# Graph attention over four layers: rows' steps beside the masks, 16-bit triangles, and VectorE's weights of layers 0 and 3 in a PSUM bank

## The edit

The rows' steps and the ends of rows are placed one to a mask instead of two to three masks, the loads of x follow them, and the stores of the first six rows of the table go between the mask loads. The classes are told after mask 13 instead of 11, and the places found ahead of the rows ended with mask 14. The second half of the weights and the vectors are loaded behind mask 1, and ScalarE doubles the weights after mask 2 instead of 1. GpSimd makes the triangles directly in 16 bits, and VectorE's five casts are gone. In layers 0 and 3 VectorE writes the weights of its own slots to PSUM bank 7, with one product of its own, and multiplies the rows by them from there; ScalarE's weights stay in SBUF.

```diff
 NV = 32
 INFO_PARTS = [(0, 7), (7, 12), (12, NT)]
-RANKED_AFTER = 11
-RANK_STEP = 9
-ROWS_ENDED = {5: [0], 6: [1], 8: [2], 9: [3], 10: [4], 11: [5, 6], 12: [7, 8], 13: [9, 10], 14: [11, 12],
-              15: [13, 14, 15]}
-STEPS_WITH = {3: [0], 4: [1], 6: [2], 7: [3], 9: [4], 10: [5], 12: [6], 13: [7], 15: [8]}
-X_WITH = {0: [0], 1: [1], 3: [2], 4: [3], 6: [4], 7: [5], 9: [6], 10: [7], 12: [8], 13: [9],
-          15: [10, 11, 12, 13, 14, 15]}
+RANKED_AFTER = 13
+RANK_STEP = 11
+ROWS_ENDED = {4: [0], 5: [1], 6: [2], 7: [3], 8: [4], 9: [5], 10: [6], 11: [7], 12: [8], 13: [9], 14: [10, 11],
+              15: [12, 13, 14, 15]}
+STEPS_WITH = {3: [0], 4: [1], 5: [2], 6: [3], 7: [4], 8: [5], 9: [6], 10: [7], 11: [8], 12: [9], 13: [10], 15: [11]}
+X_WITH = {0: [0], 1: [1], 2: [2], 3: [3], 5: [4], 6: [5], 7: [6], 8: [7], 9: [8], 10: [9], 11: [10], 12: [11],
+          13: [12, 13], 15: [14, 15]}
+STORED_WITH = {10: 0, 11: 1, 12: 2, 13: 3, 14: 4, 15: 5}
 def program(nc, x, adj, L0_W, L0_a, L0_gamma, L0_beta, L1_Wh, L1_bh, L1_Wo, L1_bo, L1_gamma, L1_beta,
...
         ranked = take(N // 2).bitcast(F16)
         codes = take(N // 2).bitcast(F16)
         later = take(4 * E // 2).bitcast(F16).rearrange("p (q s) -> p q s", q=4)
-        triangle = take(2 * E).rearrange("p (i s) -> p i s", i=2)
+        standing = take(E)
         before, ones16 = (take(P // 2).bitcast(F16) for _ in range(2))
         onehot = take(E // 2).bitcast(F16)
         counts = take(E // 2).bitcast(F16)
...
-            def load_vectors():
-            for c in range(NT):
-                if c >= 3:
-                    sp.wait_ge(mask_made, c - 2)
-                sp.dma_start(adjt[:, c % 3, :], ADJ[:, c, :]).then_inc(adj_loaded[c % 3], 16)
-                if c == 2:
-                    load_weights(sp, 1)
-                if c == 3:
-                    load_vectors()
-                for t in X_WITH.get(c, []):
-                    sp.dma_start(XH[t][:, 0:E].rearrange("p (b d) -> p b d", b=B),
-                                 x[:, t * P:(t + 1) * P, :].rearrange("b n d -> n b d")).then_inc(x_in[t // 2], 16)
...
-            for t in range(NT):
+            def load_vectors():
+            for c in range(NT):
+                if c >= 3:
+                    sp.wait_ge(mask_made, c - 2)
+                sp.dma_start(adjt[:, c % 3, :], ADJ[:, c, :]).then_inc(adj_loaded[c % 3], 16)
+                if c == 1:
+                    load_weights(sp, 1)
+                    load_vectors()
+                for t in X_WITH.get(c, []):
+                    sp.dma_start(XH[t][:, 0:E].rearrange("p (b d) -> p b d", b=B),
+                                 x[:, t * P:(t + 1) * P, :].rearrange("b n d -> n b d")).then_inc(x_in[t // 2], 16)
+                if c in STORED_WITH:
+                    store_halves(0, STORED_WITH[c])
+            for t in range(max(STORED_WITH.values()) + 1, NT):
...
                 pool.memset(w[:, :, :, :], 0.0).then_inc(consts_made, 1)
+            pool.memset(ones16, 1.0).then_inc(triangle_made, 1)
+
             def make_triangle(q):
-                t = triangle[:, q % 2, 0:P if q == 4 else E]
-                if q >= 2:
-                    pool.wait_ge(triangle_cast, q)
+                t = before if q == 4 else later[:, q, :]
                 pool.memset(t, 1.0).then_inc(consts_made, 1)
                 pool.wait_ge(consts_made, 10 + q + 1)
                 pool.affine_select(out=t, in_=t, compare_op=ALU.is_gt, fill=0.0, base=0 if q == 4 else -P * q,
...
             for c in range(NT):
                 make_mask(c)
-                if c == 1:
+                if c == 2:
                     double_weights()
                     double_products()
                 for s in STEPS_WITH.get(c, []):
...
             def find_ranks():
-                pe.wait_ge(triangle_cast, 6)
+                pe.wait_ge(triangle_made, 6)
                 pe.wait_ge(onehot_made, 1)
                 for q in range(4):
                     mm = pe.matmul(bank(BACK_BANK)[:, q * P:(q + 1) * P], onehot[:, q * P:(q + 1) * P], ones16,
...
             dve.wait_ge(ident_made, 3)
             dve.wait_ge(iota_made, 3)
-            tell(dve.tensor_copy(ones16, ones), triangle_cast, 1)
             run(dve.tensor_copy(codes, codei))
             run(dve.tensor_copy(classes, classi))
...
             def find_places():
                 dve.wait_ge(rank_summed, 1)
-                earlier = triangle[:, 0, :]
-                tell(dve.tensor_tensor(earlier, bank(BACK_BANK), onehot, ALU.mult), rank_taken, 1)
-                run(dve.tensor_reduce(rank, earlier.rearrange("p (v t) -> p t v", v=NV), AX.X, ALU.add))
+                tell(dve.tensor_tensor(standing, bank(BACK_BANK), onehot, ALU.mult), rank_taken, 1)
+                run(dve.tensor_reduce(rank, standing.rearrange("p (v t) -> p t v", v=NV), AX.X, ALU.add))
                 run(dve.tensor_scalar(place, rank, float(P * PLACE_OF[0]), None, ALU.add))
                 for r in range(1, NT):
                     further = PLACE_OF[r] - PLACE_OF[r - 1] - 1
...
                 run(dve.max(lists[:, c, 8:16], cand[:, 1, :]))
                 if c == 3:
                     make_terms()
-                if 2 <= c < 7:
-                    q = c - 2
-                    dve.wait_ge(triangle_made, q + 1)
-                    tell(dve.tensor_copy(before if q == 4 else later[:, q, :], triangle[:, q % 2, 0:P if q == 4 else E]),
-                         triangle_cast, q + 2)
                 if c == 7:
                     for xi, (lo, hi) in zip(XI, ((0, 7), (7, NT))):
                         run(dve.tensor_copy(xi[:, :, NI - 1].bitcast(I32), iot[:, lo:hi]))
...
                         run(dve.tensor_copy(xi[:, :, 2:2 + NL].bitcast(I32), lists[:, lo:hi, :]))
                         tell(dve.tensor_scalar(xi[:, :, 3 + NL:2 + 2 * NL], valid[:, lo:hi, 0:NL - 1], -NEG, NEG,
                                                ALU.mult, ALU.add), lists_made, part + 1)
+                if c == RANKED_AFTER + 1:
+                    find_places()
                 for t in ROWS_ENDED.get(c, []):
                     end_row(t)
-                if c == RANKED_AFTER:
-                    find_places()
             find_caps()
             dve.wait_ge(own_cleared, NT)
             run(dve.tensor_reduce(diag, own_bits, AX.X, ALU.add))
...
                         tell(dve.tensor_tensor(S, S, top.unsqueeze(2).to_broadcast([P, nh, K, B]), ALU.subtract),
                              scored, NT * u + t + 1)
+
+                def kept_in_bank(n):
+
+                    return bank(7)[:, 0:n * B].rearrange("p (k b) -> p k b", k=n)
+
                 def divide(u, t):
                     if 0 <= t < NT:
...
                         dve.wait_ge(exped, NT * u + t + 1)
                         run(dve.tensor_reduce(total, S.rearrange("p h k b -> p h b k"), AX.X, ALU.add))
                         run(dve.reciprocal(total, total))
+                        if UNITS[u]["add"]:
+                            n = K - act_part(u, K)
+                            run(dve.tensor_tensor(kept_in_bank(n), S[:, 0, 0:n, :], total.to_broadcast([P, n, B]), ALU.mult))
+                            K, S = K - n, S[:, :, n:K, :]
                         tell(dve.tensor_tensor(S, S, total.unsqueeze(2).to_broadcast([P, nh, K, B]), ALU.mult),
                              normed, NT * u + t + 1)
...
                     if 0 <= t < NT:
                         n = SLOTS[t] - act_part(u, SLOTS[t])
                         v = rows_of(u, t)[:, 0:n, :].rearrange("p k (b c) -> p k b c", b=B)[:, :, :, 0:D]
-                        tell(dve.tensor_tensor(v, v, scores(u, t)[:, 0, 0:n, :].unsqueeze(3).to_broadcast([P, n, B, D]),
+                        tell(dve.tensor_tensor(v, v, kept_in_bank(n).unsqueeze(3).to_broadcast([P, n, B, D]),
                                                ALU.mult), dve_weighed, NT * (u // 4) + t + 1)
                 def multiply(u, t, h, k, n):
```

More of the change, by code:

```diff
@@ L315, in program @@
         triangle_made = sem("triangle_made")
-        triangle_cast = sem("triangle_cast")
         onehot_made = sem("onehot_made")
@@ L567, in _, with store_halves @@
         def _(sp):
+            def store_halves(l, t):
+                if 0 <= t < NT:
+                    for q in range(2):
+                        m = 2 * (NT * (l // 3) + t) + q
+                        to = tabs[0] if l == 0 else owns[4]
+                        sp.wait_ge(half_staged, m + 1)
+                        sp.dma_start(to[t * P:(t + 1) * P, q * 4 * RW:(q + 1) * 4 * RW], nstage[:, m % NPS, :])\
+                          .then_inc(half_stored[m % NPS], 16)
             def load_vectors():
```

## What the kernel has to compute

```python
# x (8, 2048, 64) f32; adj (2048, 2048) int32, sparse (about 5 entries a row), symmetric, with its diagonal
# each layer: h = relu(layernorm(x)); x = x + layer(h); layer 0, and layer 3 like it:
Wh = einsum('bnf,fo->bno', h, W)
e = leaky_relu((Wh @ a[:F] + swap(Wh @ a[F:])) / dk, 0.2)        # layer 3 has no dk
attention = softmax(where(adj > 0, e, NEG_INF), axis=2)
h_prime = einsum('bij,bjo->bio', attention, Wh)
out = elu(gamma * (h_prime - mean) * rsqrt(var + eps) + beta + h)   # layer 3: relu(h_prime)
# layer 1: four heads of h h^T attention, Wo, a second attention, layer norm
# layer 2: attention of X Wq and X Wk over X Wv
```

## Baseline

| what | measured |
| --- | --- |
| median of 3 runs | 1507.19 us (1502.43 to 1507.68) |
| profiled execution | 1503.3 us, its span 1501.5 us |
| PE (TensorE) busy | 957.7 us, 64% |
| DVE (VectorE) busy | 1192.3 us, 79% |
| ACT (ScalarE) busy | 855.3 us, 57% |
| POOL (GpSimd) busy | 1006.1 us, 67% |
| DMA, mean | 135 GB/s |
| mean granted TensorE clock | 0.822 |

### Profiler output for the unedited kernel

One profiled execution on the slowest core, in us unless ns is written; L12 is line 12 of the kernel. 1 busy time (PEld: TensorE's weight loads), 2 busy tenths in 40 slices (PEclk: granted clock), 3 DMA queues, 4 the chain that ended last, 5 costly groups with the idle time before them and its releaser, 6 DMA issues. The chain is left out here.

```text
span 1501.5 us, 16950 instructions
## 1 busy us (share of the span) xinstructions
PE 957.7 (64%) x4663; PEld 669.8 (45%) x4663; DVE 1192.3 (79%) x1526; ACT 855.3 (57%) x2899; POOL 1006.1 (67%) x982
## 2 busy tenths in 40 slices
PE   2467455661698876488899966575716547645672
PEld 1245122221587765487788822231206547632230
DVE  4978468985999999999999168999868999846361
ACT  4666235566376564366787736678965557642220
POOL 3314688834887885398787377887667887558881
PEclk9788677875899997799999987777757768878786
DMA  7847877523132331102111054533145555267566
GB/s 241 273 114 290 286 229 228 178 78 140 56 93 78 110 109 29 36 29 78 50 50 36 29 182 133 161 93 118 58 151 157 169 147 150 87 205 213 167 201 156
DMA packets 108294, 202.19 MB, mean 135 GB/s; under 512 B 48320, under 2 KB 56800, under 8 KB 106144
## 3 DMA queue, kind: packets, MB, share of 16 engines
q0 software_dynamic: 38384, 128.36, 27.9%
q1 hardware_dynamic: 68840, 72.46, 15.0%
q10 hardware_dynamic: 968, 0.21, 0.1%
HBM read 149.97 MB, written 55.21 MB: 137 GB/s over the span
## 5 line engine op out<-in xcount | busy, mean ns | idle before, releaser
L805 POOL TENSOR_TENSOR big<-big 128x512 f32<-128x512 f32 x373 | 376.4, 1040 | 122.2 <-DVE big L1866 108.0
L1091 ACT ACTIVATE big<-big 128x64 f32<-128x64 f32 x1496 | 370.9, 339 | 146.5 <-DVE big L1866 138.3
L1909 DVE TENSOR_REDUCE big<-big 128x32 f32<-128x2048 f32 (+4 forms) x126 | 297.6, 2362 | 4.4
L1446 PE MATMUL PS<-big,ident 128*128 128x512 f32 x348 | 194.4, 720 | 135.6 <-DVE big L1893 67.9
L1465 PE MATMUL PS<-ident,big 128*128 128x128 f32 x1740 | 227.2, 290 | 43.0 <-POOL big L805 35.2
L1465 PEld LDWEIGHTS PS<-ident,big 128*128 128x128 f32 x1740 | 213.7, 152 | 53.2 <-issue 25.9
L1901 DVE TENSOR_TENSOR big<-big,PS 128x2048 f32<-128x2048 f32 (+4 forms) x84 | 198.5, 2363 | 17.6 <-PE PS L1477 14.4
L778 POOL DMA_INDIRECT big<-tab,SI x142 | 176.4, 1242 | 46.5 <-issue 44.9
L1446 PEld LDWEIGHTS PS<-big,ident 128*128 128x128 f32 x348 | 78.1, 232 | 250.1 <-issue 223.2
L778 POOL DMA_INDIRECT big<-h_rows,SI x142 | 138.0, 972 | 38.4 <-issue 29.3
L1462 PE MATMUL PS<-big,ident 128*128 128x512 f32 x174 | 109.3, 791 | 58.7 <-POOL big L805 55.4
(11 more groups left out here) (182 smaller groups left out, 1684.8 us busy)
## 6 DMA issues: line engine op xcount, KB each, us to landing
big<-in_adj SPq DMA_DIRECT2D x16, 1024.0 KB, 7.2
own<-big SPq DMA_DIRECT2D x48, 256.0 KB, 2.0
big<-own SPq DMA_DIRECT2D x48, 256.0 KB, 3.3
big<-xs SPq DMA_DIRECT2D x8, 1024.0 KB, 9.0
tab<-big SPq DMA_DIRECT2D x32, 132.0 KB, 2.0
own<-big SPq DMA_DIRECT2D x32, 132.0 KB, 1.9
big<-own SPq DMA_DIRECT2D x16, 264.0 KB, 3.4
big<-in_x SPq DMA_DIRECT2D x16, 256.0 KB, 7.8
```

The source lines that it names most:

```text
L805: ins = pool.tensor_tensor(bd(wbuf[:, i % NWB, j, :]), bd(rows[:, k + j, :]), over_d(S[:, h, k + j, :], B), ALU.mult)
L1091: ins = act.activation(to, row, ACT.Copy, scale=S[:, h, k + j, b:b + 1])
L1446: mm = pe.matmul(to.rearrange("p (b d) -> p b d", b=B), ident[:, :], rows[:, k, :].rearrange("p (b c) -> p b c", b=B)[:, :, 0:D], start=(k ...
L1909: run(dve.tensor_reduce(scores(u, t)[:, h, k:k + n, :].rearrange("p k b -> p (k b)"), bd(prod[:, 0:n * E]), AX.X, ALU.add))
```

## Measured

New time over old: 0.9725, so faster.

The changed kernel took 1465.65 us (median of 4 runs, 1459.18 to 1467.88) beside 1506.95 us for the kernel before (4 runs): ratio 0.9725, 95% interval 0.9689 to 0.9761. Its profiled execution took 1465.91 us, with a span of 1464.2 us and a mean granted clock of 0.830 (before: 0.822).

The account below looks back on a forecast made before the run. VectorE was taken to limit the preparation and layer 0, GpSimd's gathers layer 3. 1507 - 9 (preparation) - 10 (layer 0) - 20 (layer 3) = 1468 us, 8 times in 10 between 1455 and 1484 us.

Parts of the forecast that it names:

- The size in the gathers: Layers 0 and 3: 142 gathers fall from 1242 to 972 ns each, 38 us of GpSimd, 19 us in each layer.
- Layer 3, forecast 20 us: Layer 3, paced by GpSimd's gathers: gives some 20 us, scatters included, once gathers are no longer stretched.
- Layer 0, forecast 10 us: Layer 0, paced by VectorE: some 13 us of waits go, less 3 us for added products, 10 us gained.
- waits for ScalarE's squares: Layer 0: VectorE's 15.5 us of waits, from centring queued behind the gathers; some 13 us should go.
- The sixteen added products: Layer 0: small extra VectorE products, claimed to cost 3 us against the shorter waits.
- The preparation, forecast 9 us: Before the first gather: it starts at about 147 us instead of 155.9 us, held by the traffic of the scatters.
- ranking the rows two masks later: Preparation: takes back the shorter wait's gain, so places are ready near 112 us, about as before (110.8 us).
- VectorE's shorter wait for the third mask: Preparation: with weights doubled one mask later, about 7 us of the 11.8 us wait go.
- scatters of rows no longer waiting for ScalarE: End of the preparation: rows' steps nearly done, so sixteen scatters follow each other; first gather 9 us sooner.
- The five casts that fell away: Preparation: VectorE's casts of triangles go along with about 7 us of its wait; no size of their own given.

## Looking back

### Why the prediction was right, and which reason was not

The forecast was 1468 us: 9 us less in the preparation (the time up to the first gather), 10 us less in layer 0 and 20 us less in layer 3. The kernel took 1465.65 us, and the three parts lost 8.9, 10.4 and 19.5 us.

**The main cause.** Of some 37 us that the profiled span lost, 30 us are lost in layers 0 and 3, by moving VectorE's weights to a PSUM bank. There VectorE had multiplied rows by weights with both operands in SBUF, and of 29 indirect DMAs that GpSimd began during such a product, 27 lasted until 0.82 to 0.87 us after its end. With the weights in PSUM none of them took more than 1.00 us. With the bank undone alone the kernel took 1494.4 us, where the kernel before took 1501.0 us in the same runs (ratio 0.9949; 0.9725 with the bank), and a gather of these layers cost 1239 ns instead of 972 ns. With the same instructions and only the weights' place changed from PSUM to SBUF it took 1491.4 us and a gather cost 1265 ns. With the bank alone, and the preparation as before, it took 1473.8 us (ratio 0.9827), and a gather cost 972 ns.

The Trainium skill states this as a rule (SBUF — State Buffer, Who interferes with whom): a VectorE instruction with two SBUF inputs contends with a GpSimd instruction that reads SBUF, and one with at most one SBUF input, outside the 2-port modes, doesn't. The runs agree: 6.14 us for an indirect DMA beside a 5.49 us product with two SBUF inputs, 0.95 to 1.00 us for each of four beside the same product with one. The same list tells of a probe in which such products did not stall a DMA; for the indirect DMAs here the measurement decides, and they are stalled.

**The size in the gathers: right.** I had forecast that the 142 gathers of the two layers would fall from 1242 to 972 ns each, 38 us of GpSimd in all; their busy time fell from 176.4 to 138.0 us.

**Layer 3, forecast 20 us: right, measured 19.5 us.** GpSimd paces this layer. Its busy time there fell by more, 25.7 us (109.5 to 83.8 us), because the scatters of finished rows had been stretched too (21.6 to 15.9 us, beside 87.9 to 68.0 us for the gathers); some of it turned into new waits. GpSimd's waits for VectorE's finished rows went from 4.7 to 9.2 us and for TensorE's release of buffers from 1.5 to 3.7 us.

**Layer 0, forecast 10 us: right as a sum, 10.4 us, by luck: two terms were mis-sized and cancel.** VectorE paces it, and its waits for ScalarE's squares, which hung on GpSimd's centring queued behind the gathers, were forecast to lose 13 us. They lost 9.5 (15.5 to 6.0 us; 15.4 and 14.9 us in the two kernels whose weights went back to SBUF). The sixteen added products were forecast to cost 3 us. They took 5.0 us of VectorE, but its busy time there stayed at 161.5 to 161.8 us, since its other operations lost 4.8 us in sum (the scaling of means alone went from 6.2 to 2.7 us). Where the added products stand without the bank, the layer is no longer than without them (213.1 and 213.2 us).

**The preparation, forecast 9 us: right in size (8.9 us), wrong in the reason given for it.** I argued that ranking the rows two masks later would take back what VectorE's shorter wait for the third mask gave, and that the gain would come from the scatters of rows no longer waiting for ScalarE. The path was as described: the third mask started 7.5 us sooner (31.48 to 23.95 us), the places of the rows were ready at about the same time (110.8 and 111.4 us), and fourteen of the sixteen scatters then ran close together. The last two still waited 3.3 and 2.6 us for ScalarE, which had itself waited 7.9 us for stores of the table, in a stretch in which the DMA engines moved 311 GB/s.

But most of the gain doesn't come from the new order of the steps. With the old steps and ranks put back and the sooner weights kept, the first gather came at 148.5 us and the ratio was 0.9738. With the weights loaded and doubled late and all else kept, it came at 156.6 us, no sooner than with the old preparation. From the start of the fourth mask to the first gather the three kernels with the old steps took 118.4 to 120.2 us, and the four with the new steps and the late ranks 116.3 to 116.8 us. So of the 8.9 us, 6.7 are the fourth mask's sooner start (36.86 to 30.20 us), which the sooner weights bring, and some 2 us are the new order's. For the rest the new order only moves the waiting from between the scatters to ahead of the places. The five casts that fell away are small: VectorE's busy time in the preparation went from 109.7 to 107.6 us.

What stays open is whether the sooner load of the weights or their later doubling brings this start, and what makes layers 1 and 2 take 960 us in one execution and 968 us in another.

### What to carry to other kernels

Where GpSimd issues gathers beside VectorE's products, look for single gathers as long as a product: their mean hides them (1242 ns, where nearly all took 953 ns), and the small operand moved to PSUM freed them here at no cost to the product (2421 ns; 2429 ns before). Ask of each layer which engine paces it before counting the gain: GpSimd lost 25.7 us of busy time in the layer it paces, worth 19.5 us, and 22.2 us in the one VectorE paces, worth 10.4 us. Where an early load lets the first engine of a chain start sooner, try that alone before reordering what stands between: here it brought 7.4 of the 8.9 us with the old order kept.

### What the runs showed of the hardware that was not expected

It seems that GpSimd's instructions hold VectorE up as well. In the kernel before, the timeline of layer 0 (all engines):

```profile
239.55 1.71 DVE L1822 TENSOR_SCALAR stats<-stats 128x8 f32<-128x8 f32 x1
...
240.17 1.05 POOL L789 TENSOR_TENSOR big<-big,stats 128x512 f32<-128x512 f32 x1
```

Eight elements a partition take VectorE 0.17 us elsewhere (the median of this line); here they took 1.71 us and ended within 0.05 us of GpSimd's centring product of 1.05 us. In layer 0 of the changed kernel all sixteen instructions of this line took 171 to 173 ns. It didn't go away altogether: over all layers 10 of its 48 instructions took 0.29 us or more before and 8 of 48 in the changed kernel, up to 1.78 and 1.48 us, and each of these ended within 0.04 us of the end of an instruction of GpSimd. No run was made for this alone, so that the one waited for the other is read from the timelines and not shown.
